# Post-norm layer of causal linear attention and expert-choice FFN: front rewritten in groups of 512 tokens, rows gathered instead of scattered, one expert's threshold found ahead of the rest

### What is the reference?

```python
# x: (8, 2048, 1024) f32
Q  = elu(x @ Wq.T) + 1          # 64 columns
Kf = elu(x @ Wk.T) + 1
V  = x @ Wv.T
num = einsum('bsk,bskm->bsm', Q, cumsum(Kf[..., :, None] * V[..., None, :], axis=1))
den = einsum('bsk,bsk->bs', Q, cumsum(Kf, axis=1))[..., None]
x = layernorm(x + (num / (den + 1e-6)) @ Wo.T)

Sm = swapaxes(softmax(einsum('bsh,eh->bse', x, Wg)), 1, 2)
G, I = top_k(Sm, 512)                       # each of 8 experts takes 512 of 2048 tokens
ex  = take_along_axis(x[:, None], I[..., None], axis=2)
h1  = gelu(einsum('bekh,ehf->bekf', ex, W1) + b1)     # F = 4096
out = G[..., None] * (einsum('bekf,efh->bekh', h1, W2) + b2)
x = layernorm(x + zeros_like(x).at[arange(b)[:, None, None], I].add(out))
```

### What was edited?

The program is written anew around the same FFN. The host hands over x transposed, and the core reads it once, in four groups of 512 tokens, f32; GpSimd and ScalarE cast it, and each group's projection and attention is placed between the output matmuls of the group before. The transposed x, plus the attention's output, is summed in PSUM by TensorE (transposes and matmuls into one bank), and the gate's logits are computed from the same operands ahead of the norm, with the mean subtracted from the gate's weights. The threshold of expert 0 is found first, by 6 rounds of 31 candidates; the other seven in 10 rounds of 7 candidates between the first expert's matmuls. Rows are gathered from a bf16 copy in HBM, 4 indirect transfers an expert, and transposed on TensorE. Six weight pieces are issued early; the first gather is issued ahead of the seventh and later ones; the ring has 13 slots. The bias b2 and the gate's factor are applied as PSUM is read. The last expert's rows are not added to HBM: they are gathered, normalized and scattered to the output, while the other rows are normalized during the last expert.

```diff
--- before.py
+++ after.py
...
-            sync.wait_ge(s_cast, 16 * HT)
-            for j in range(HT):
-                sync.dma_start(out=xT(j), in_=xbf_dram[:, 128 * j:128 * (j + 1)],
-                               transpose=True).then_inc(s_xt, 16)
...
-            for e in range(E):
-                sync.wait_ge(s_scat[e], 16 * nchunks)
-                if e > 1:
-                    sync.wait_ge(s_tffn, (e - 2) * T_FFN + nslots + FT)
-                for t in range(9):
-                    sync.dma_start(out=exT2[e % 2][:, t * KSEL:(t + 1) * KSEL],
-                                   in_=compact[e][:, 128 * t:128 * (t + 1)],
-                                   transpose=True).then_inc(s_exl2[e % 2], 16)
...
+            sync.dma_start(out=xf[0], in_=x_d[0]).then_inc(s_x[0], 16)
...
+            for g in range(1, NG):
+                sync.dma_start(out=xf[g], in_=x_d[g]).then_inc(s_x[g], 16)
...
+                sync.wait_ge(s_x1, cc + 1)
+                sync.dma_start(out=x1acc[128 * cc:128 * (cc + 1), :],
+                               in_=xs[cc % 4]).then_inc(s_xs[cc % 4], 16)
+                sync.wait_ge(s_cv, cc + 1)
+                sync.dma_start(out=x1b_d[128 * cc:128 * (cc + 1), :],
+                               in_=xb[cc % 4]).then_inc(s_xb[cc % 4], 16)
...
-            def scatters(e, lo=0, hi=None):
...
-                for ct in range(lo, hi):
...
+            def gather(e):
+                gpsimd.wait_ge(s_id, e + 1)
+                if e == 0:
+                    gpsimd.wait_ge(s_nt, 2 * NG)
+                    gpsimd.wait_ge(s_y, NCH)
+                    for i in range(4):
+                        gpsimd.wait_ge(s_xb[i], 64)
+                for s in range(4):
...
                     gpsimd.indirect_dma_start(
-                        compact[e], IOA(off_i[:, ct, e:e + 1], 0),
-                        xbf[:, ct, :], None,
-                        bounds_check=bcreg[0], oob_is_err=False,
-                    ).then_inc(s_scat[e], 16)
...
+                        xg[:, s, :], None, x1b_d, IOA(idx[:, e, s:s + 1], 0),
+                    ).then_inc(s_gat[s], 16)
...
+            for gi in range(6):
+                wload(gi)
+            for g in range(NG):
+                if g + 2 < NG:
+                    xcast(g + 2)
+                for c in range(4):
+                    xconv(4 * g + c)
+            gather(0)
+            for i in range(4):
+                gpsimd.wait_ge(s_xs[i], 64)
+            for gi in range(6, RING):
+                wload(gi)
+            for gi in range(RING, E * NPC):
+                e, k = divmod(gi - RING, NPC)
+                wload(gi)
+                if k == 0 and e > 0:
+                    adds(e - 1)
+                if e == 0 and k == 10:
+                    gather(1)
+                if 0 < e < 7 and k == 3:
+                    gather(e + 1)
...
+            def ymm(g, c):
+                cc = 4 * g + c
+                yt = yy[cc % 2]
+                cs = slice(128 * c, 128 * (c + 1))
+                if c == 0:
+                    tensor.wait_ge(s_x[g], 16)
+                    if g == 0:
+                        tensor.wait_ge(s_cf, 16)
+                        tensor.wait_ge(s_ge, 1)
+                        tensor.wait_ge(s_wot, 16)
+                if cc >= 2:
+                    tensor.wait_ge(s_x1, cc - 1)
+                for j in range(8):
+                    tensor.matmul(yt[:, 128 * j:128 * (j + 1)], xf[g][:, j, cs], IDF,
+                                  is_transpose=True, start=(j % 4 == 0), stop=False)
+                if cc >= 1:
+                    tensor.wait_ge(s_lg, cc)
+                lo_ = 9 * c
+                for j in range(8):
+                    tensor.matmul(b7[:, lo_:lo_ + 9], xf[g][:, j, cs], wgc[:, j, :],
+                                  start=(j == 0), stop=False)
+                if c == 0:
+                    tensor.wait_ge(s_nt, 2 * g + 2)
+                tensor.matmul(b7[:, lo_:lo_ + 9], ndtf[:, cs], gws[:], start=False, stop=True)
+                tensor.matmul(yt[:, 0:512], ndtb[:, cs], wot[:, 0:512], start=False, stop=True)
+                tensor.matmul(yt[:, 512:1024], ndtb[:, cs], wot[:, 512:1024],
+                              start=False, stop=True).then_inc(s_y, 1)
...
-            for i in range(BIS):
-                tensor.wait_ge(s_vsel, 2 * i + 1)
-                if i > 0:
-                    tensor.wait_ge(s_vsel, 2 * (i - 1) + 2)
-                tensor.matmul(ps_n[:, 0:S16], eg16[:], cmpb[:],
-                              start=True, stop=True).then_inc(s_tsel, 1)
...
+            for g in range(1, NG):
+                ymm(g - 1, 0)
+                attn(g)
+                ymm(g - 1, 1)
+                if g + 1 < NG:
+                    proj(g + 1)
+                ymm(g - 1, 2)
+                num(g)
+                ymm(g - 1, 3)
+                trn(g)
+            for c in range(4):
+                ymm(3, c)
+
+            for r in range(6):
+                tensor.wait_ge(s_q5, r + 1)
+                tensor.matmul(b6[:, 0:31], onb[:], cnt[:], start=True, stop=True
+                              ).then_inc(s_p5, 1)
+            rank(1, 0)
+            pick(0)
+            for s in range(4):
+                extr(0, s)
...
+                        for r in range(10):
+                            if kk == 1 + (5 * r) // 2:
+                                tensor.wait_ge(s_q3, r + 1)
+                                tensor.matmul(b6[:, 0:7], EG, cnt3[:],
+                                              start=True, stop=True).then_inc(s_p3, 1)
...
+            def nrm_a(cc):
+                vector.wait_ge(s_y, cc + 1)
+                lo_ = 9 * (cc % 4)
+                vector.tensor_copy(lgs[:, cc, :], b7[:, lo_:lo_ + 9]).then_inc(s_lg, 1)
+                vector.wait_ge(s_lg, cc + 1)
+                dv(vector.tensor_tensor(m2[:, cc:cc + 1], lgs[:, cc, 8:9], lgs[:, cc, 8:9],
+                                        ALU.mult))
+                vector.wait_ge(s_sq, cc + 1)
+                vector.scalar_tensor_tensor(var[:, cc:cc + 1], ssq[:, cc:cc + 1], 1.0 / D,
+                                            m2[:, cc:cc + 1], ALU.mult,
+                                            ALU.subtract).then_inc(s_va, 1)
+
+            def nrm_b(cc):
+                vector.wait_ge(s_rs, cc + 1)
+                if cc >= 4:
+                    vector.wait_ge(s_xs[cc % 4], 16 * (cc // 4))
+                    vector.wait_ge(s_cv, cc - 3)
+                vector.tensor_scalar(xs[cc % 4], yy[cc % 2][:], lgs[:, cc, 8:9],
+                                     rstd[:, cc:cc + 1], ALU.subtract,
+                                     ALU.mult).then_inc(s_x1, 1)
...
+            for r in range(6):
+                sh = 25 - 5 * r
+                if r == 0:
+                    vector.wait_ge(s_ci, 16)
+                    cfr = ci[:, C_K5:C_K5 + 31].bitcast(F32)
+                else:
+                    cfr = candf
+                dv(vector.tensor_tensor(cmp5[:], sm0.broadcast_to((128, 31, 16)),
+                                        cfr.unsqueeze(2).broadcast_to((128, 31, 16)),
+                                        ALU.is_ge))
+                with nc.allow_low_precision(reason="0/1 counts <=16 exact in bf16"):
+                    vector.reduce_sum(cnt[:].unsqueeze(2), cmp5[:], AX).then_inc(s_q5, 1)
+                if r == 0:
+                    nrm_b(15)
+                if 1 <= r <= 4:
+                    gsplit(3, r - 1)
+                vector.wait_ge(s_p5, r + 1)
+                dv(vector.tensor_scalar(mk[:], b6[:, 0:31], float(KSEL) - 0.5, None,
+                                        ALU.is_ge, ALU.add, accum_out=kst[:]))
+                dv(vector.tensor_scalar_mul(ksh[:], kst[:], float(1 << sh)))
+                dv(vector.tensor_tensor(lo[:], lo[:], ksh[:], ALU.bitwise_or))
+                if r < 5:
+                    dv(vector.tensor_tensor(
+                        cand[:], ci[:, C_K5 + 31 * (r + 1):C_K5 + 31 * (r + 2)],
+                        lo[:].broadcast_to((128, 31)), ALU.bitwise_or))
...
```

More of the change, by code:

```diff
@@ L78, in build_program @@
[L78 to L121, removed]
@@ L214, in sem @@
             return st_.enter_context(nc.semaphore(name))
[L216 to L239, removed]
@@ new lines, in build_program @@
+        xf = [a.rearrange("p (j t) -> p j t", j=8) for a in xf]
+        xtb = [ring[:, 11 + i, :].rearrange("p (j t) -> p j t", j=8) for i in range(2)]
+        wqk = rsl(6, 0, 1024).rearrange("p (j m) -> p j m", j=8)
+        wkv = rsl(6, 1024, 2048).rearrange("p (j m) -> p j m", j=8)
+        wo_f = rsf(6, 1024, 1536).rearrange("p (j m) -> p j m", j=8)
+        ndtf = ring[0:64, 6, 3072:4096].bitcast(F32)
+        junk = ohb[:, 8:16, :].rearrange("p a b -> p (a b)")
+        ktf = ohb[:, 0:8, :].rearrange("p a b -> p (a b)").bitcast(F32)
@@ new lines, in build_program @@
+        kt_m = ktf[:, 0:256].rearrange("p (c m) -> p c m", c=4)
```

(321 more changed lines are left out.)

1550 lines of the change are left out of this document (656 added, 894 removed).

### Where does the old version spend its time?

One profiled execution on the slowest core, in us unless ns is written; L12 is line 12 of the kernel. 1 busy time (PEld: TensorE's weight loads), 2 busy tenths in 40 slices (PEclk: granted clock), 3 DMA queues, 4 the chain that ended last, 5 costly groups with the idle time before them and its releaser, 6 DMA issues.

```text
span 1870.9 us, 15771 instructions; the slowest of 8 cores (1841.9 to 1870.9 us)
## 1 busy us (share of the span) xinstructions
PE 1098.5 (59%) x4924; PEld 524.3 (28%) x4924; DVE 311.7 (17%) x1061; ACT 291.1 (16%) x539; POOL 330.1 (18%) x436
## 2 busy tenths in 40 slices
PE   0115434343100059939999649999559999499500
PEld 0102323232000024314444214444224444144200
DVE  1104233323255200100000000000000100000064
ACT  0001222222000022013021013031012030031032
POOL 1200000000000323115152115071124161020100
PEclk9999555555555579969999869999779999799855
DMA  9980111111500069999999989999999999971354
GB/s 116 148 162 9 56 45 68 46 68 45 14 1 1 26 122 150 122 104 175 169 166 172 154 83 188 174 143 182 183 68 183 157 159 186 178 137 22 71 186 147
DMA packets 154610, 214.47 MB, mean 115 GB/s; under 512 B 105508, under 2 KB 105636, under 8 KB 154530
## 3 DMA queue, kind: packets, MB, share of 16 engines
q0 software_dynamic: 68480, 164.72, 53.6%
q1 hardware_dynamic: 77794, 48.72, 15.9%
q10 hardware_dynamic: 8256, 0.03, 0.6%
HBM read 295.12 MB, written 75.56 MB: 198 GB/s over the span
## 4 chain that ended last, share of the span: by engine, by line
PE 38%; DMA 19%; SPq 17%; DVE 11%; issue 7%; POOL 3%; ACT 3%; DVEq 1%; ACTq 0%; POOLq 0%
SPq L444 15%; PE ps_a L713 9%; PE ps_b L713 9%; DMA compact<-xbf,off_i 5%; DMA exT<-compact 4%; PE ps_g L662 3%; PE ps_n L738 3%; PE ps_c L738 3%; PE ps_b L738 3%; PE ps_a L738 3%; DMA out<-ring 3%; POOL compact L498 2%; DMA exT<-b 2%; DVE ovl L871 1%; ACT exT L1043 1%
## 5 line engine op out<-in xcount | busy, mean ns | idle before, releaser
L498 POOL DMA_INDIRECT compact<-xbf,off_i x128 | 127.5, 996 | 609.3 <-issue 607.5
L713 PE MATMUL ps_a<-exT,ring 128*128 128x512 bf16 x832 | 205.0, 391 | 0.3
L713 PE MATMUL ps_b<-exT,ring 128*128 128x512 bf16 x832 | 201.1, 386 | 0.0
L1091 ACT ACTIVATE big<-ps_a,b1f 128x512 bf16<-128x512 f32 x128 | 87.9, 687 | 705.0 <-PE ps_a L713 702.9
L481 POOL DMA_DIRECT2D ring<-w x106 | 62.3, 587 | 484.5 <-PE ps_b L713 296.9
L697 PE MATMUL ps_tr<-identb_s,exT 32*128 32x32 bf16 x32 | 2.1, 179 | 199.8 <-DMA exT<-compact 198.6
L713 PEld LDWEIGHTS ps_b<-exT,ring 128*128 128x128 bf16 x832 | 82.9, 100 | 103.1 <-issue 8.7
L713 PEld LDWEIGHTS ps_a<-exT,ring 128*128 128x128 bf16 x832 | 82.5, 100 | 102.3 <-issue 8.8
L738 PE MATMUL ps_n<-ring,big 128*128 128x512 bf16 x432 | 111.0, 380 | 0.0
L738 PE MATMUL ps_c<-ring,big 128*128 128x512 bf16 x432 | 111.0, 380 | 0.0
L738 PE MATMUL ps_b<-ring,big 128*128 128x512 bf16 x432 | 111.0, 380 | 0.0
(11 more groups left out here) (193 smaller groups left out, 1078.2 us busy)
## 6 DMA issues: line engine op xcount, KB each, us to landing
ring<-w POOLq DMA_DIRECT2D x212, 512.0 KB, 25.5
ovl<-w POOLq DMA_DIRECT2D x44, 512.0 KB, 26.7
ovl<-x SPq DMA_DIRECT2D x16, 512.0 KB, 4.2
x1acc<-ovl SPq DMA_DIRECT2D x16, 512.0 KB, 2.9
ring<-x1acc SPq DMA_DIRECT2D x16, 512.0 KB, 4.5
out<-ring SPq DMA_DIRECT2D x16, 512.0 KB, 5.2
xbfd<-x POOLq DMA_DIRECT2D x8, 512.0 KB, 27.5
compact<-xbf,off_i POOLq DMA_INDIRECT x128, 30.6
```

Of the source, the lines that this page charges most:

```text
L498: gpsimd.indirect_dma_start(compact[e], IOA(off_i[:, ct, e:e + 1], 0), xbf[:, ct, :], None, bounds_check=bcreg[0], oob_is_err=False,).then ...
L713: mm = tensor.matmul(psum[:, 0:KSEL], slot[gi % RING][:, kt, 128 * jj:128 * (jj + 1)], exT2[e % 2][:, kt * KSEL:(kt + 1) * KSEL], start=(k ...
L1091: scalar.activation(h1T(kk), psum[:, 0:KSEL], AF.Gelu_apprx_tanh, bias=b1f[:, kk, e:e + 1]).then_inc(s_affn, 1)
```

### What were the times without the change?

| | before |
|---|---|
| time, median of 3 runs (lowest to highest) | 1943.44 us (1865.55 to 1972.6) |
| profiled execution: span of its slowest core | 1870.9 us |
| PE busy | 1098.5 us (59%) |
| DVE busy | 311.7 us (17%) |
| ACT busy | 291.1 us (16%) |
| POOL busy | 330.1 us (18%) |
| HBM read / written | 295.12 / 75.56 MB |
| bytes on the software DMA queue | 164.72 MB |
| mean granted TensorE clock, slowest core | 0.792 |

### Did it help?

Change in run time: -33.5%.

| | before | after |
|---|---|---|
| time, median | 1948.85 us (4 runs) | 1246.61 us (4 runs, 1244.32 to 1249.93) |
| ratio of undisturbed executions | | 0.6649, 95% interval 0.6584 to 0.6714 |
| profiled execution: span of its slowest core | 1870.9 us | 1248.3 us |
| PE busy | 1098.5 us (59%) | 1040.5 us (83%) |
| mean granted clock, slowest core | 0.792 | 0.890 |

What follows compares the result with a forecast made beforehand. It took a serial front and the FFN to set the end: 210 us to the FFN's start, 929 us for eight experts and 15 us for the last norm sum to 1154 us; predicted 1155 us, range 1095 to 1220 us.

Steps and rivals of the forecast that it cites:

- The FFN starts near 210 us: Front before the FFN: chunks 150 us, loading 25 us, search to gather 35 us, so FFN near 210 instead of 671 us.
- attention at about PE's old busy time: Front: the 16 chunks go at about the old stage's PE time, 150 us, an estimate from the busy column.
- the start: Beginning of the kernel: loading the first group and the constants adds 25 us.
- the six rounds, ranks, indices and the gather: Between chunks and FFN: 6 search rounds instead of 34, with ranks, indices and the gather, take 35 us.
- Every expert takes 116 us: FFN: with rows gathered ahead, all eight experts take 116 us each, 929 us, without the 150.6 us of waits.
- The weights leave little slack: FFN weight queue: weights need 817 us, 102 us an expert; adds and gathers leave little slack at DMA share 0.92.
- The strongest way to the other side: FFN: TensorE granted only the lower clock level instead of 0.91; an expert some 211 us, whole about 1910 us; slower 0.01.
- the last norm shrinks from 71 us to about 15 us: End of the kernel: the last norm, 71 us before, was to take about 15 us.

### Why the prediction missed, and what caused the outcome

The main cause of the outcome is the shorter front: the first FFN matmul starts at 201.8 us instead of 675.5 us, 473.7 of the 622.6 us that the profiled span lost. Reading x transposed, once, and the small weights ready made took 125.9 us off the start; the chunks took 194.1 us less; search, ranks and the first rows 153.7 us less. Of that, three parts were undone alone on the chip: starting a chunk before the one ahead is normalized is worth 49.0 us, hiding the search of seven experts under the first expert 32.3 us, and issuing the first gather ahead of seven weight pieces 29.3 us. The rest (six rounds for 34, shorter chunks, no transposes of weights) is read from the two traces and was not undone.

The second cause is the FFN: seven experts took 811.2 us instead of 963.2 us, with TensorE's waits for transposed tables, 150.6 us in all, gone.

The prediction, step by step:

- The FFN starts near 210 us: it started at 201.8 us. The mechanism held for attention at about PE's old busy time (150 us forecast, 137.7 us from the first projection to the last chunk): from 80 to 155 us PE was busy 70.7 of 75 us. The sum came nearer than its parts, which is luck: the start took 17.6 us for 25 us forecast, and the six rounds, ranks, indices and the gather took 46.5 us for 35 us.
- Every expert takes 116 us: experts 1 to 6 took 113.1 us each and the first 132.4 us, seven together 811.2 us against 813 us forecast, so two misses cancel. The first expert paid 7.8 us of waits for the search of the other seven, which the forecast had put under its matmuls at no price, and some 7 us for the second expert's rows. The granted clock was 0.98 in the expert of 116 us (the fourth, in the kernel before), whose first 8 matmuls after a pause took 3.57 us where 8 take 1.73 us at 2.4 GHz, and 1.00 here; that is part of the 3 us, and the cause of the rest stays open.
- The weights leave little slack: true by the DMA share, 1.03 to 1.04, but PE was busy 112.5 of 113.1 us, so the share did not set the pace. The full queue told at the end instead.
- The strongest way to the other side, TensorE granted only the lower level through the FFN, didn't happen: the granted clock there was 1.00, which is 2.4 GHz.
- **The step that failed: the last norm shrinks from 71 us to about 15 us.** The last expert and the norm were given 116 + 15 = 131 us and took 235.3 us, 104 us more; the rest of the sum was 10 us too high. The prediction gave no working for the 15 us, and its range reached up for the weights only. The term rests on the plan of the change, that the rows outside the last expert are normalized while that expert runs. Two things broke that, and each was taken away on the chip. The additions, issued at 1021.9 us, landed only at 1085.7 us, among weights on one queue: with the last expert's later weights nearly left out, they landed in 17 us and the kernel took 1200.02 us, 46.6 us less. And the norm itself is a chain on VectorE of about 14 us for each of 8 pairs: without it the kernel took 1175.4 us, 71.2 us less, of which 66 us lie behind the start of the chain on VectorE. The two runs each stand alone; both together were not run, and their gains need not add up.

The stall that looks like the cause, 76.3 us of TensorE waiting for PSUM in the last expert, is not: with VectorE's order changed so that it vanished, the kernel took 1242.89 us.

Why a pair takes 14 us can be read from the chain of the changed kernel:

```profile
1127.79 0.18 DVE fvt L1012
...
1132.98 0.17 DVE fy L1021
...
1134.14 0.34 SPq L328
```

From 1127.79 to 1133.2 us VectorE does 19 operations on 128x2 numbers, 0.27 us from start to start, 5.4 us a pair for one inverse square root; and the store of a chunk (L328) stands ahead of the load that the next pair needs in SyncE's program, so that for all ten buffers only two chunks are loaded ahead. Loading further ahead was not run. The Trainium skill, "VectorE: DVE Perf Modes", section "The TRN2 errata — SBUF-src ops pay a fixed extra latency per instruction", says that such operations pay a fixed cost however small they are; the trace agrees: 0.17 us for 2 elements a partition and 0.83 us for 1024 (L1024).

On the additions: the weights' queue carries weights, gathers and additions alike, and 2 MB of additions landed in 17 us with little on the queue, and in 64 us on the full one; the first gather landed in 5.3 us with seven pieces issued behind it, and in 39.9 us with the seven ahead of it. So for the gather it is the order of issue that counts. The Trainium skill, "DMA: Bandwidth & Descriptors", section "Two DMAs through the same engine are not ordered", says that within one queue of one DMA engine descriptors start in order, though they are pipelined; the gather's two times agree, and the additions' two don't contradict it. The Trainium skill, "DMA: Bandwidth & Descriptors", section "SWDGE vs HWDGE vs iDMA", adds that adding during a transfer is left to GpSimd's queue; no run here tried another.

### What carries over to other kernels?

When a stage is moved under another, follow its start and its own chain to the end: work that "can hide" hides only if what it waits for lands early and if its serial length fits in the time that is left. On a queue that is full of prefetch, a small transfer that someone waits for pays for what is issued ahead of it, so issue it first, as the first gather here (29.3 us), and look for the others like it: the second expert's gather still cost the first expert some 7 us. The longest stall of the busiest engine need not lie on the critical path: take the stall away alone before building on it.

### What did the runs show of the hardware?

TensorE was granted 1.00 on each of the 8 cores from 340 to 1000 us, nearly all of experts 1 to 6; on the slowest core, 16 matmuls of 512 columns took 3.45 us, 0.216 us each; experts that follow each other without a pause repeat closely (113.14 us from 334.23 to 447.37 us, 113.13 us from there to 560.50 us). A DMA share above 1.00 with TensorE never waiting for weights in the middle of the FFN was not expected: the share says that the queues always have work, not that somebody waits for it.
